# Three PSUM banks for the edge products, the mish ratio in SBUF, edges turned three groups ahead, receivers' numbers kept as floats

**Trace summary.** One profiled execution on the slowest core, in us unless ns is written; L12 is line 12 of the kernel. 1 busy time (PEld: TensorE's weight loads), 2 busy tenths in 40 slices (PEclk: granted clock), 3 DMA queues, 4 the chain that ended last, 5 costly groups with the idle time before them and its releaser, 6 DMA issues.

```text
span 2217.7 us, 42512 instructions
## 1 busy us (share of the span) xinstructions
PE 1618.5 (73%) x11986; PEld 1553.1 (70%) x11986; DVE 2114.0 (95%) x4349; ACT 1726.1 (78%) x2717; POOL 1617.4 (73%) x1640
## 2 busy tenths in 40 slices
PE   5467777777777777777777777877876867877775
PEld 5467667767766777677777766867766866776775
DVE  3589999999999999999999999999999999999998
ACT  1588878888888888888888888888887887887883
POOL 1577777777777777777777777777777777777771
PEclk9789988898899888988988998898898898889987
DMA  6653445445445454454454454354454454454440
GB/s 195 224 187 132 132 154 189 132 161 183 132 168 176 132 173 170 132 171 172 132 179 165 132 184 160 132 192 152 132 195 150 132 200 144 133 206 138 135 133 20
DMA packets 114811, 347.24 MB, mean 157 GB/s; under 512 B 47245, under 2 KB 74116, under 8 KB 101228
## 3 DMA queue, kind: packets, MB, share of 16 engines
q1 hardware_dynamic: 60418, 239.37, 29.1%
q0 software_dynamic: 52224, 107.06, 17.1%
q10 hardware_dynamic: 2142, 0.49, 0.1%
HBM read 337.04 MB, written 9.74 MB: 156 GB/s over the span
## 4 chain that ended last, share of the span: by engine, by line
DVE 30%; POOL 25%; issue 20%; DMA 11%; PE 11%; ACTq 1%; ACT 1%; DVEq 1%; POOLq 0%; SPq 0%
POOL gath L711 25%; DMA gath<-xs_table,src_i 10%; DVE tbuf L1126 4%; DVE Z L1193 4%; DVE tbuf L1117 4%; DVE onehot L1098 3%; DVE onehotT L1090 3%; DVE Z L1109 3%; PE ps_sum L806 3%; PE ps_z L793 3%; PE ps_z L794 3%; DVE logit L1132 1%; PE ps_z L747 1%; DVE ps_ends L1156 1%; DMA xr_table<-Z 1%
## 5 line engine op out<-in xcount | busy, mean ns | idle before, releaser
L711 POOL DMA_INDIRECT gath<-xs_table,src_i x1632 | 1616.4, 990 | 557.8 <-issue 470.5
L793 PE MATMUL ps_z<-we_sb,edgeT 128*128 128x128 f32 x3264 | 725.5, 309 | 29.8 <-DMA xr_buf<-xr_table 20.0
L794 PE MATMUL ps_z<-xr_buf,onehotT 128*128 128x128 f32 x3264 | 716.5, 306 | 0.0
L806 PE MATMUL ps_sum<-Z,onehot 128*128 128x132 f32 x3264 | 477.9, 296 | 320.6 <-DVE att L1212 204.4
L806 PEld LDWEIGHTS ps_sum<-Z,onehot 128*128 128x128 f32 x3264 | 430.8, 205 | 353.7 <-DVE onehot L1098 136.5
L793 PEld LDWEIGHTS ps_z<-we_sb,edgeT 128*128 128x128 f32 x3264 | 583.6, 223 | 35.4 <-issue 20.6
L794 PEld LDWEIGHTS ps_z<-xr_buf,onehotT 128*128 128x128 f32 x3264 | 581.1, 222 | 0.0
L899 ACT ACTIVATE tbuf<-Z,c_zmax 128x512 f32<-128x512 f32 x408 | 294.0, 720 | 308.7 <-DVE Z L1109 308.0
L906 ACT ACTIVATE tbuf<-tbuf,c_zmax 128x512 f32<-128x512 f32 x408 | 294.7, 722 | 13.3
L909 ACT ACTIVATE tbuf<-tbuf,c_one 128x512 f32<-128x512 f32 x408 | 294.6, 722 | 13.3
L912 ACT ACTIVATE tbuf<-tbuf,c_one 128x512 f32<-128x512 f32 x408 | 294.6, 722 | 13.3
(11 more groups left out here) (103 smaller groups left out, 726.8 us busy)
## 6 DMA issues: line engine op xcount, KB each, us to landing
edge_buf<-in_edge_attr_dram SPq DMA_DIRECT2D x51, 2048.0 KB, 8.6
dst_wide<-in_dst_dram SPq DMA_DIRECT2D x51, 2048.0 KB
gath<-xs_table,src_i POOLq DMA_INDIRECT x1632, 2.5
xr_buf<-xr_table SPq DMA_DIRECT2D x51, 64.0 KB
xr_in<-xr_table SPq DMA_DIRECT2D x51, 64.0 KB
x_in<-in_x_dram SPq DMA_DIRECT2D x51, 64.0 KB, 1.9
out_dram<-y_out SPq DMA_DIRECT2D x51, 64.0 KB, 1.6
xs_table<-dst_wide SPq DMA_DIRECT2D x2, 896.0 KB
```

Source lines behind the costliest of these rows:

```text
L711: nc.gpsimd.indirect_dma_start(gath[:, t, :], None, xs_dram, bass.IndirectOffsetOnAxis(ap=src_i[:, b, t:t + 1], axis=0))\
L793: nc.tensor.matmul(ps_z[q][:, j, :], edgeT[:, q, j, :], we_sb[:, :], start=True, stop=False)
L794: mm = nc.tensor.matmul(ps_z[q][:, j, :], onehotT[:, g % NR, j, :], xr_buf[:, b, :], start=False, stop=True)
L806: mm = nc.tensor.matmul(ps_sum[:, 0:ZC], onehot[:, g % NO, t - a, :], Zv[:, b, t, :], start=(t == 0), stop=(t == T - 1))
```

**Starting point.**

| | before |
|---|---|
| median of 3 runs | 2217.55 us |
| the profiled execution | 2219.67 us, span 2217.7 us, granted clock 0.883 |
| VectorE (DVE) busy | 2114.0 us (95%) |
| ScalarE (ACT) busy | 1726.1 us (78%) |
| TensorE (PE) matmul busy | 1618.5 us (73%) |
| GpSimd (POOL) busy | 1617.4 us (73%) |
| GpSimd idle before its gathers | 557.8 us, of which 470.5 us "issue" |
| VectorE busy from 1220 to 2190 us | 957.81 of 970 us |
| chain that ended last | DVE 30%, POOL 25%, issue 20%, DMA 11%, PE 11% |

**Reference program.**

```python
sent  = nodes[senders] @ Ws + Ws_b                       # e x h x d
e_att = sent + edges @ We + We_b
recv  = nodes[receivers] @ Wr + Wr_b
logits = mish(e_att + recv) @ attn_w + attn_b            # mish(x) = x * tanh(softplus(x))
w = exp(logits - segment_max(logits, receivers)[receivers])
w = w / segment_sum(w, receivers)[receivers]
out = segment_sum(w * e_att, receivers)
return layernorm(x + out)                                # no scale, no shift
```

**Change tried.** The receivers' numbers (`dst_all`) are loaded early, turned to float once by VectorE, and stored to a float table in DRAM; `dst_wide` is loaded from that table as float, so `onehotT` is made from float instead of int32. The last `Exp` of the mish ratio writes `tbuf` in SBUF instead of the PSUM tile `ps_ratio`, and VectorE's mish step reads `tbuf` and `Z`, both in SBUF; the bank goes to a third `ps_z`. The wait of the products on `z_ready` is that of three banks (`Z_BACK`). `edgeT` has four buffers, and turning and copying the edges run three groups ahead instead of two. The sums, the finish of a window (`attended`, `moments`) and the two steps for the standard deviation move one group later; the maxima over partitions move ahead of the mish step in group 2. `after(*two_after(...))` and `three_after(...)` are the same group.

```diff
--- before.py
+++ after.py
@@ -35,6 +35,9 @@
 NT = 4
 NO = 4
 NR = 4
+NE = 4
+NZ = 3
+Z_BACK = [2, 2, 5, 3, 3, 3, 3, 3]
 GN = 125
 FAR = 2.0 ** 100
 TINY = 1e-30
@@ -51,8 +54,8 @@
 
 MSG_NEXT = {4: [0, 1], 5: [2], 6: [3], 7: [4]}
 MSG_LAST = {0: [5], 1: [6], 2: [7]}
-SUM_NEXT = {5: [0], 6: [1], 7: [2, 3]}
-SUM_LAST = {0: [4], 1: [5], 2: [6], 3: [7]}
+SUM_NEXT = {6: [0, 1], 7: [2]}
+SUM_LAST = {0: [3], 1: [4], 2: [5], 3: [6], 4: [7]}
 NCONST = 3
 NLATER = 10
 VCONST = 12
@@ -91,6 +94,7 @@
         xs_dram = nc.dram_tensor("xs_table", [N, D], F32).ap()
 
         xr_dram = nc.dram_tensor("xr_table", [N, D], F32).ap()
+        dst_dram = nc.dram_tensor("dst_table", [E], F32).ap()
         max_dram = nc.dram_tensor("max_table", [N + GN, H], F32).ap()
         acc_dram = nc.dram_tensor("acc_table", [N + GN, ZC], F32).ap()
         z_dram = nc.dram_tensor("z_rows", [E, D], F32).ap()
@@ -102,12 +106,12 @@
         Z = sb("Z", [P, 2, T * ZC])
         Zv = Z[:, :, :].rearrange("p b (t c) -> p b t c", c=ZC)
         onehot = sb("onehot", [P, NO, GT, P])
-        dst_wide = sb("dst_wide", [P, 2, CAP], I32)
+        dst_wide = sb("dst_wide", [P, 2, CAP])
         xT_all = sb("xT_all", [P, J, GN])
         xr_buf = sb("xr_buf", [P, 2, D])
         xr_in = sb("xr_in", [P, 2, D])
         tbuf = sb("tbuf", [P, NT, GT * D])
-        edgeT = sb("edgeT", [P, 2, GT, P])
+        edgeT = sb("edgeT", [P, NE, GT, P])
         onehotT = sb("onehotT", [P, NR, GT, P])
         src_i = sb("src_i", [P, 2, T], I32)
         dst_i = sb("dst_i", [P, 2, T], I32)
@@ -180,8 +184,9 @@
         x_all = flatZ[0:GN, 0:J * D].rearrange("p (j d) -> p j d", d=D)
         xr_stage = x_all
         dst_all = flatZ[0:GN, J * D:J * D + EP].bitcast(I32)
-        flat_wide = dst_wide[:, :, :].rearrange("p b f -> p (b f)").bitcast(F32)
+        flat_wide = dst_wide[:, :, :].rearrange("p b f -> p (b f)")
         xs_stage = flat_wide[0:GN, 0:J * D].rearrange("p (j d) -> p j d", d=D)
+        dst_f = tbuf[0:GN, :, :].rearrange("p k f -> p (k f)")[:, 0:EP]
         fall = onehot[0:GN, :, :, :].rearrange("p o t n -> p (o t n)")[:, 0:EP - 1]
 
 
@@ -189,8 +194,7 @@
             return ctx.enter_context(nc.psum_tensor(name, shape, F32))
 
         ps_edgeT = [ps(f"ps_edgeT{i}", [P, GT, P]) for i in range(2)]
-        ps_z = [ps(f"ps_z{i}", [P, GT, D]) for i in range(2)]
-        ps_ratio = ps("ps_ratio", [P, GT * D])
+        ps_z = [ps(f"ps_z{i}", [P, GT, D]) for i in range(NZ)]
         ps_sum = ps("ps_sum", [P, 512])
         ps_dve = ps("ps_dve", [P, 512])
         attn_row = ps_dve[:, 0:D]
@@ -207,6 +211,8 @@
         s_later = sem("s_later")
         s_xall = [sem(f"s_xall{i}") for i in range(len(X_LOADS))]
         s_dall = sem("s_dall")
+        s_dst_f = sem("s_dst_f")
+        s_dtable = sem("s_dtable")
         s_pool = sem("s_pool")
         s_vconst = sem("s_vconst")
         s_xT_ps = sem("s_xT_ps")
@@ -299,9 +305,9 @@
 
             return (w, b, g + 1) if g + 1 < NG else (w + 1, 1 - b, 0)
 
-        def two_after(w, b, g):
-
-            return after(*after(w, b, g))
+        def three_after(w, b, g):
+
+            return after(*after(*after(w, b, g)))
 
         def before(w, b, g):
             return (w, b, g - 1) if g else (w - 1, 1 - b, NG - 1)
@@ -587,7 +593,7 @@
                     .then_inc(dst_landed[b], 16)
 
             def load_wide(b, start):
-                sp.dma_start(dst_wide[:, b, :], dst[bass.ds(start, CAP)].unsqueeze(0).to_broadcast([P, CAP]))\
+                sp.dma_start(dst_wide[:, b, :], dst_dram[bass.ds(start, CAP)].unsqueeze(0).to_broadcast([P, CAP]))\
                     .then_inc(wide_landed[b], 16)
 
             def first_row(w):
@@ -632,6 +638,13 @@
             for c, (a, z) in enumerate(X_LOADS):
                 for lo, hi in ROW_PARTS:
                     sp.dma_start(x_all[lo:hi, a:z, :], xw[lo:hi, a:z, :]).then_inc(s_xall[c], 16)
+            by_part = dst.rearrange("(p j) -> p j", j=EP)
+            sp.dma_start(dst_all, by_part).then_inc(s_dall, 16)
+
+            sp.dma_start(next_first[0:GN - 1, :], by_part[1:GN, 0:1], allow_slow_non_contiguous=True)\
+                .then_inc(s_dall, 16)
+            sp.dma_start(next_first[GN - 1:GN, :], by_part[GN - 1:GN, EP - 1:EP], allow_slow_non_contiguous=True)\
+                .then_inc(s_dall, 16)
             load_edges(0, 0)
 
             def store_columns(table, stage, a, z, landed):
@@ -642,15 +655,11 @@
             for a, z in TABLE_STORES:
                 sp.wait_ge(s_xs, -(-z // GT))
                 store_columns(xs_dram, xs_stage, a, z, s_table)
+            sp.wait_ge(s_dst_f, 1)
+            sp.dma_start(dst_dram.rearrange("(p j) -> p j", j=EP), dst_f).then_inc(s_dtable, 16)
             sp.wait_ge(s_table, 16 * 2 * len(TABLE_STORES))
+            sp.wait_ge(s_dtable, 16)
             load_wide(0, 0)
-            by_part = dst.rearrange("(p j) -> p j", j=EP)
-            sp.dma_start(dst_all, by_part).then_inc(s_dall, 16)
-
-            sp.dma_start(next_first[0:GN - 1, :], by_part[1:GN, 0:1], allow_slow_non_contiguous=True)\
-                .then_inc(s_dall, 16)
-            sp.dma_start(next_first[GN - 1:GN, :], by_part[GN - 1:GN, EP - 1:EP], allow_slow_non_contiguous=True)\
-                .then_inc(s_dall, 16)
             for a, z in XR_STORES:
                 sp.wait_ge(s_xs, NB + -(-z // GT))
                 store_columns(xr_dram, xr_stage, a, z, s_xrtable)
@@ -783,15 +792,14 @@
             def products(w, b, k, g):
 
                 a, n = GROUPS[g]
-                q = g % 2
                 pe.wait_ge(edgeT_ready, at(w, g))
                 pe.wait_ge(onehotT_ready, at(w, g))
-                wait(pe, z_ready, at(w, g) - 2)
+                wait(pe, z_ready, at(w, g) - Z_BACK[g])
                 if g == 0:
                     pe.wait_ge(xr_landed[b], k * 16 + 16)
                 for j in range(n):
-                    nc.tensor.matmul(ps_z[q][:, j, :], edgeT[:, q, j, :], we_sb[:, :], start=True, stop=False)
-                    mm = nc.tensor.matmul(ps_z[q][:, j, :], onehotT[:, g % NR, j, :], xr_buf[:, b, :],
+                    nc.tensor.matmul(ps_z[g % NZ][:, j, :], edgeT[:, g % NE, j, :], we_sb[:, :], start=True, stop=False)
+                    mm = nc.tensor.matmul(ps_z[g % NZ][:, j, :], onehotT[:, g % NR, j, :], xr_buf[:, b, :],
                                           start=False, stop=True)
                 mm.then_inc(z_ps, 1)
 
@@ -825,7 +833,7 @@
                 for g in range(NG):
                     if there(w):
                         products(w, b, k, g)
-                    w1, b1, g1 = two_after(w, b, g)
+                    w1, b1, g1 = three_after(w, b, g)
                     if there(w1) and there(w):
                         turn(w1, b1, k if w1 is w else (k + b if b else k), g1)
                     for m in SUM_LAST.get(g, []) if there(w - 2) else []:
@@ -842,6 +850,7 @@
             pe.wait_ge(s_xs, 2 * NB)
             turn(0, 0, 0, 0)
             turn(0, 0, 0, 1)
+            turn(0, 0, 0, 2)
             run(pe, window)
             pe.wait_ge(fin, (W - 1) * FIN)
             pe.wait_ge(s_shift, 4)
@@ -885,15 +894,16 @@
 
             def copy_edgeT(w, b, g):
                 n = GROUPS[g][1]
-                q = g % 2
                 act.wait_ge(edgeT_ps, at(w, g))
-                wait(act, z_ps, at(w, g) - 2)
-                nc.scalar.copy(edgeT[:, q, 0:n, :], ps_edgeT[q][:, 0:n, :]).then_inc(edgeT_ready, 1)
+                wait(act, z_ps, at(w, g) - NE)
+                nc.scalar.copy(edgeT[:, g % NE, 0:n, :], ps_edgeT[g % 2][:, 0:n, :]).then_inc(edgeT_ready, 1)
 
             def bound(w, b, g):
 
                 a, n = GROUPS[g]
                 act.wait_ge(z_ready, at(w, g))
+                if g == 0 and not there(w - 1):
+                    act.wait_ge(s_dtable, 16)
                 wait(act, logit_ready, at(w, g) - NT)
                 tb = tbuf[:, g % NT, 0:n * D].rearrange("p (t d) -> p t d", d=D)
                 nc.scalar.activation(tb, Zv[:, b, a:a + n, 0:D], ACT.Relu, bias=c_zmax[:, 0:1], scale=-1.0)\
@@ -912,9 +922,7 @@
                     nc.scalar.activation(tb, tb, ACT.Ln, bias=c_one[:, 0:1]).then_inc(ln_done, 1)
                 else:
                     act.wait_ge(ln_done, at(w, g))
-                    wait(act, mish_ready, at(w, g) - 1)
-                    nc.scalar.activation(ps_ratio[:, 0:GROUPS[g][1] * D], tb, ACT.Exp, bias=c_ln2[:, 0:1],
-                                         scale=-1.0).then_inc(ratio_ready, 1)
+                    nc.scalar.activation(tb, tb, ACT.Exp, bias=c_ln2[:, 0:1], scale=-1.0).then_inc(ratio_ready, 1)
 
             def items(w):
                 act.wait_ge(ends_ps, w + 1)
@@ -937,8 +945,10 @@
 
             def window(w, b, k):
                 for g in range(NG):
-                    w1, b1, g1 = two_after(w, b, g)
+                    w1, b1, g1 = three_after(w, b, g)
                     here, coming = there(w), there(w1) and there(w)
```

(24 more changed lines are left out.)

**After the run.** Run time went up by 1.3%.

The changed kernel is slower: 2245.56 us median of 6 runs (2240.90 to 2255.48) against 2217.35 us, a ratio of 1.0132 with a 95% interval of 1.0112 to 1.0152. The forecast was 2183 us, faster. The profiled execution of after was its quickest (2237.06 us, span 2235.5 us), so the traces can explain 18 us of the 28 us. The executions of after spread over 15 us and the six of before beside them over 3 us; but 15 further executions of before spread over 17 us (2216.52 to 2233.48, median 2217.51), so the spread is not put down to the change.

What follows compares the result with a forecast made beforehand. VectorE (41.3 to 39.5 us a window) and GpSimd (40.0 or 41.33 us) were taken to bound the kernel. Between 2144 and 2210 us it took the middle, about 0.7 us saved per window, 35 us: 2183 us, range 2145 to 2222.

Steps and rivals of the forecast that it cites:

- VectorE and GpSimd both set the pace; TensorE and ScalarE have slack: Whole kernel: VectorE busy 957.81 of 970 us, GpSimd gathering back to back; shorter waits of TensorE and ScalarE bring little.
- A float onehotT takes about 0.48 us instead of 0.70, 1.8 us a window: VectorE, eight times a window: 0.22 us saved each, at about 0.55 ns per element; VectorE from 41.3 to 39.5 us.
- half the gain: Middle taken for the whole kernel: about 0.7 us saved per window, 35 us in all.
- the case of the stride: VectorE's onehotT: if its strided read and not the type sets the rate, only 0.03 us each, 12 us in all.
- The ratio in SBUF changes neither pace by itself: Mish step of VectorE beside GpSimd's gathers: moving the ratio from PSUM to SBUF was given no effect on either pace.
- The strongest way to slower: Float onehotT takes GpSimd's SBUF port; 408 gathers 0.14 us longer, 57 us, about 2270 us; slower by over 0.2%: 0.18.
- GpSimd's long gathers come from its coupling with VectorE, or are its own: GpSimd's pace per window: 40.0 us if coupling lengthens gathers (2144 us total), 41.33 us if they are its own (2210 us).
- The later sums and finish are worth a few us: With third bank and deeper turning, later sums remove waits of TensorE and ScalarE, which have slack: a few us.

**Why the forecast was wrong.**

The cause of the slowdown: the gain that the forecast counted on, a faster onehotT, was nothing, and two parts of the change cost time. First, the mish step (VectorE's `tbuf` step on the ratio and `Z`) now has both inputs in SBUF, and gathers (the indirect DMAs that fetch the senders' rows) that GpSimd issues while it runs take longer. Done alone, that took the kernel from 2217.5 to 2276.3 us: the mish step stayed as long as before (680 ns), gathers behind it were 0.26 us longer on average (0.003 before), and VectorE's waits for gathers went from 2.7 to 49.2 us. Second, the sums and the finish of a window (of 4096 edges), moved one group later, took it to 2229.1 us alone. About half of that is VectorE's own: one gap of 0.12 us a window between the score step and its reduction that nothing fills any more. All of the change but the ratio in SBUF and the third bank took 2236.5 us, so of the 28 us lost 19 come without them and 9 with them. The float receivers alone changed nothing measurable (2219.6 us).

In the profiled execution after, which shows 18 of the 28 us, VectorE's steps from start to start took 17.2 us more than before over 44 of the 51 windows: 5.2 in that unfilled gap, and 9.7 before the add of the gathered rows, where the profile shows it waiting for gathers (4.2 us) and for TensorE's products (1.7 us). The excess of the gathers (what they take above 0.945 us each) rose from 74 to 92 us.

Step by step:

- *VectorE and GpSimd both set the pace; TensorE and ScalarE have slack.* Right in the main. The third bank and turning three groups ahead brought nothing: the change with only its moves undone took 2278.3 us, the ratio in SBUF alone 2276.3 us. TensorE's slack is thin, though: with the moves alone VectorE waited 2.2 us for products where it had not before.
- *A float onehotT takes about 0.48 us instead of 0.70, 1.8 us a window.* Wrong, and the largest term of the sum. It was read from steps of 128 contiguous elements; onehotT reads its 512 elements 32 apart. With the float receivers alone it took 704 ns, as before, and the kernel 2219.6 us (ratio 0.9992 to 1.0015). The forecast had named the stride as a doubt and then counted on half the gain all the same; the 12 us that it left for the case of the stride did not come either. The Trainium skill, "VectorE: DVE Perf Modes", "The perf-mode tier table", has a float `tensor_scalar` from SBUF to SBUF at twice the rate; this trace does not agree for this operand. No run here had an unstrided one of this size, so that the stride is the reason is a guess, not shown.
- *The ratio in SBUF changes neither pace by itself.* Wrong: alone it cost 59 us. The forecast gave no reason for putting this term at nothing. The step's own duration indeed did not change; the price is paid on the other engine. That a second SBUF input is enough, without ScalarE or the tile of the ratio, was shown by a different step: with the attention row moved from PSUM to SBUF, the score step kept its 0.68 us and the kernel took 2337.4 us. The Trainium skill, "SBUF — State Buffer", "Who interferes with whom", says that a VectorE instruction with two SBUF inputs contends with a GpSimd instruction that reads SBUF, through a shared read interface, and calls the shared pair of ports an exclusive lock. The traces agree: a gather that starts 0.1 to 0.2 us behind such a mish step was 0.41 us longer, one 0.4 to 0.5 us behind 0.13 us. The same section of the Trainium skill infers that such a step does not hold up the generation of DMA descriptors. The gathers here are DMAs that GpSimd issues, and they were held up; the measurement decides.
- *The strongest way to slower is a float onehotT that takes a port from GpSimd.* The right kind of mechanism on the wrong instruction. onehotT lengthened gathers already before, as int32: those that start up to 0.6 us behind it carried 28 us of excess in the kernel before. Its type changed nothing (27 us with float alone).
- *GpSimd's long gathers come from its coupling with VectorE, or are its own.* They come from the coupling: in the kernel before, 70 of the 74 us of excess lie in the 405 of 1632 gathers that start up to 0.6 us behind the start of an onehotT or in which one starts. The forecast hoped that a faster VectorE would remove them; VectorE got no faster, and more steps collided.
- *The later sums and finish are worth a few us.* Wrong in sign: they cost 12 us alone. VectorE loses one filled gap of 0.12 us a window, about 6 us, and waits 2.2 us for products. GpSimd's stream grows by 6 us as well, but VectorE's waits for gathers did not grow (1.7 us, against 2.7 before), so that this part costs anything by itself is not shown. The rest of the 12 us is open.

The parts do not add. 59 us (ratio) and 12 us (moves) would be 71; the whole change lost 28. With the moves in place the ratio in SBUF and the third bank cost 9 us (in the medians; the two profiled executions took the same time), and with the ratio in SBUF the moves gain 33. With the ratio in SBUF the moves took the excess from 134 to 92 us and VectorE's waits for gathers from 49 to 4 us. The likely reason is that they changed the distances between VectorE's steps and the gathers; why just this alignment settles was not worked out, and no row of the trace of before gives it. Also open: the 7 us between the moves alone and all but the ratio (float table, turning three ahead; the float table alone was within the noise), and the 9 us by which the median after lies above its profiled execution. That the time stayed within 28 us of before, and not 59, is luck as far as the forecast goes: it saw neither of the two costs, nor that the moves would hide most of the first.

**What to carry to other kernels.**

Before moving an operand from PSUM to SBUF, look whether it gives a VectorE instruction its second SBUF input while GpSimd runs without a pause; the harm shows in the other engine's durations, not in its own. When an engine's records have one common length and a few longer ones, line up the long ones with the other engines' starts, by distance: an excess that falls as the distance grows, down to nothing, points to something that the other engine's step holds. Then ask which engine waits for which: a longer stream costs time only where someone waits for it. And take a rate only from an instruction with the same access pattern; where an operand's stride is the doubt, half the gain is no safe middle.

**What the runs showed of the hardware.**

- A `tensor_scalar` of 512 elements from SBUF to SBUF, its input read 32 elements apart, took 704 ns as int32 and as float alike, and gathers that started while it ran were longer: by 0.53 us at 0 to 0.1 us behind its start, by 0.15 us at 0.4 to 0.5 us (both after).
- One row of 128 numbers (in each partition), moved from PSUM to SBUF, cost 119 us (5.4%): the mean gather went from 990 to 1075 ns, and VectorE's waits for gathers between 200 and 2200 us came to 113.9 us.
- Two streams without gaps can keep step: before, the gathers of each of 27 successive windows in mid-run took 41.3 to 41.4 us; after, those of the same windows took 41.5 to 42.6 us.
